# VectorE work of the first chunks moved one chunk on, the folded bias as four matmuls in the last chunk, and the last output tile in two parts

## What was changed

Four edits. (1) In chunk 2 VectorE no longer splits the gate/up weights of chunk 4; it does so in chunk 3, ahead of those of chunk 5. The expert choice moves from chunk 2 to chunk 4, and the router weights' steps from two portions (chunks 3, 4) to four (chunks 4 to 7). (2) The bias moves from chunk 42 to chunk 47. VectorE multiplies the third layer's matrix by the bias column ahead of it (chunks 40, 41), so that four one-column products with a column of ones replace eight and the zero matmul. (3) The final tile of chunk 44 moves behind the loop, and the last tile of all is made as 384 and 128 columns in two banks, evicted by ScalarE and VectorE, stored through two queues. (4) The zeros of the warm-up matmuls are one column, read again and again.

```diff
+SPLIT = 384
-ROW_AT = (38, 39, 40, 41)
+ROW_AT = (38, 38, 39, 39)
+BIAS_TERM_AT = (40, 41)
 FOLD_AT = (40, 41)
-BIAS_AT = 42
+BIAS_AT = ALL - 1
-FINAL_AT = (44,)
-ROUTER_AT = (3, 4)
+PICK_AT = 4
+ROUTER_AT = (4, 5, 6, 7)
...
-        zeros = sb("zeros", [P, P + TN], BF16)
+        zeros = sb("zeros", [P, 1], BF16)
...
-        early_banks = bank_y[0], bank_x, bank_y[0]
-        final_banks = bank_z, bank_y[1], bank_x, bank_y[0]
+        early_banks = bank_y[0], bank_x, bank_z, bank_y[0]
+        final_banks = bank_y[1], bank_x, bank_z, bank_y[0]
...
 # sync
-            for n in range(KT * HALVES):
+            for n in range(KT * HALVES - 1):
                 sp.wait_ge(final_out, KT * HALVES + n + 1)
                 sp.dma_start(outT[1, n % KT, :, half(1 - n // KT)], last_y[n]).then_inc(final_stored, 16)
+            sp.wait_ge(last_out, 1)
+            sp.dma_start(outT[1, KT - 1, :, SPLIT:TN], last_y[KT * HALVES - 1][:, SPLIT:]).then_inc(final_stored, 16)
...
 # gpsimd
+            pool.memset(ones[:], 1.0).then_inc(ones_done, 1)
...
 # scalar
                 if n == 0:
-                    final_result(1, early_banks[0])
-                    final_result(2, early_banks[1])
+                    final_result(0, early_banks[0])
+                    final_result(1, early_banks[1])
+                if n == 1:
+                    final_result(2, early_banks[2])
                 if n == KT:
-                    final_result(3, early_banks[2])
+                    final_result(3, early_banks[3])
                 x1_high(1, *X1_ORDER[n])
...
+            n = KT * HALVES - 1
+            act.wait_ge(final_mm, n + 1)
+            act.activation(last_y[n][:, :SPLIT], final_banks[n][:, :SPLIT], ACT.Identity,
+                           bias=bias_out[:, 1, KT - 1:KT]).then_inc(final_out, 1)
+            act.wait_ge(final_out, KT * HALVES + n + 1)
+            act.dma_start(outT[1, KT - 1, :, :SPLIT], last_y[n][:, :SPLIT]).then_inc(final_stored, 16)
...
 # vector
+                for b in range(BATCHES):
+                    if c == BIAS_TERM_AT[b]:
+                        dve.wait_ge(b12_done, BATCHES)
+                        dve.wait_ge(eye_added, 2 * BATCHES)
+                        dve.tensor_scalar(bias_term[:, b, :], mixed[:, 1, b, 0:HID], b12[:, b, 0:1], None, ALU.mult
+                                          ).then_inc(term_done, 1)
+                        dve.wait_ge(term_done, KT * b + 1)
+                        dve.scalar_tensor_tensor(bias_term[:, b, :], mixed[:, 1, b, HID:], b12[:, b, 1:2],
+                                                 bias_term[:, b, :], ALU.mult, ALU.add).then_inc(term_done, 1)
...
                 recombine(c)
+                if c == PLAIN + 1:
+                    gate_up_low(PLAIN + 2)
                 if c == PLAIN:
-                    gate_up_low(3)
-                if c + 2 < ALL:
+                    gate_up_low(PLAIN + 1)
+                elif c + 2 < ALL:
                     gate_up_low(c + 2)
-                if c == PLAIN:
+                if c == PICK_AT:
                     choose_experts()
...
-                for part in range(2):
+                for part in range(len(ROUTER_AT)):
                     if c == ROUTER_AT[part]:
                         router_weights(part)
...
+            n = KT * HALVES - 1
+            dve.wait_ge(final_mm, n + 2)
+            dve.tensor_scalar(last_y[n][:, SPLIT:], acc[0][1][:, SPLIT:], bias_out[:, 1, KT - 1:KT], None, ALU.add
+                              ).then_inc(last_out, 1)
...
 # tensor
             def bias_products(place):
-                pe.matmul(place[:], zeros[:, 0:P], zeros[:, P:], start=True, stop=False, skip_group_check=True)
                 for b in range(BATCHES):
                     for m in range(KT):
-                        for k in range(KT):
-                            ins = pe.matmul(place[:, b * KT + m:b * KT + m + 1],
-                                            mixed[:, 1, b, k * HID + m * P:k * HID + (m + 1) * P],
-                                            b12[:, b, k:k + 1], start=False, stop=k == KT - 1,
-                                            skip_group_check=True)
+                        ins = pe.matmul(place[:, b * KT + m:b * KT + m + 1], bias_term[:, b, m * P:(m + 1) * P], ones[:],
+                                        start=b == 0 and m == 0, stop=True, skip_group_check=True)
...
             for _ in range(WARM_UP):
-                pe.matmul(bank_y[1][:], zeros[:, 0:P], zeros[:, P:], start=True, stop=True)
+                pe.matmul(bank_y[1][:], zeros[:].to_broadcast([P, P]), zeros[:].to_broadcast([P, TN]), start=True, stop=True)
...
             down(ALL - 2, 0, (1,))
-            final_tile(early_banks[0], 0, 1, 1).then_inc(aux_mm, 1)
+            pe.wait_ge(operand_low, 10)
+            pe.wait_ge(bias_done, BATCHES)
+            final_tile(early_banks[0], 0, 1, 0).then_inc(aux_mm, 1)
             pe.wait_ge(gelu_done[0], ALL)
-            final_tile(early_banks[1], 0, 0, 0).then_inc(aux_mm, 1)
+            final_tile(early_banks[1], 0, 1, 1).then_inc(aux_mm, 1)
             down(ALL - 1, 1)
+            pe.wait_ge(gelu_done[1], ALL)
+            final_tile(early_banks[2], 0, 0, 0).then_inc(aux_mm, 1)
             down(ALL - 1, 0)
-            pe.wait_ge(final_out, 2)
-            final_tile(early_banks[2], 0, 0, 1).then_inc(aux_mm, 1)
+            pe.wait_ge(final_out, 1)
+            final_tile(early_banks[3], 0, 0, 1).then_inc(aux_mm, 1)
             for n in range(KT * HALVES):
-                if n >= 2:
+                if n >= 1:
                     pe.wait_ge(final_out, n + 1)
-                final_tile(final_banks[n], 1, 1 - n // KT, n % KT).then_inc(final_mm, 1)
+                if n < KT * HALVES - 1:
+                    final_tile(final_banks[n], 1, 1 - n // KT, n % KT).then_inc(final_mm, 1)
+            for out, columns in ((final_banks[KT * HALVES - 1], slice(0, SPLIT)), (acc[0][1], slice(SPLIT, TN))):
+                final_tile(out, 1, 0, KT - 1, columns).then_inc(final_mm, 1)
```

More of the change, by code:

```diff
@@ L141, in bass_moe_lora_masked_mixtures @@
         b12 = sb("b12", [P, BATCHES, KT])
+        bias_term = sb("bias_term", [P, BATCHES, HID])
+        ones = sb("ones", [P, 1])
         bias_out = sb("bias_out", [P, BATCHES, KT])
@@ L216, in bass_moe_lora_masked_mixtures @@
         b12_done = sem("b12_done")
+        ones_done = sem("ones_done")
+        term_done = sem("term_done")
         product_done = sem("product_done")
@@ L228, in bass_moe_lora_masked_mixtures @@
         final_stored = sem("final_stored")
+        last_out = sem("last_out")
         block = ctx.enter_context(nc.Block())
@@ L312, in _ @@
                              ).then_inc(stored, 16)
-            for n in range(KT * HALVES):
+            for n in range(KT * HALVES - 1):
                 sp.wait_ge(final_out, KT * HALVES + n + 1)
                 sp.dma_start(outT[1, n % KT, :, half(1 - n // KT)], last_y[n]).then_inc(final_stored, 16)
+            sp.wait_ge(last_out, 1)
+            sp.dma_start(outT[1, KT - 1, :, SPLIT:TN], last_y[KT * HALVES - 1][:, SPLIT:]).then_inc(final_stored, 16)
             sp.wait_ge(stored, 16 * KT * HALVES)
-            sp.wait_ge(final_stored, 16 * KT * HALVES)
+            sp.wait_ge(final_stored, 16 * (KT * HALVES + 1))
         @block.gpsimd
@@ L408, in seed_y @@
                         act.wait_ge(operand_low, 9 + b)
[L409 to L412, removed]
                 act.copy(bank_y[c % 2][:], bank_x[:]).then_inc(seed_done, 1)
@@ L458, in later_layers @@
                         x1_high(0, *X1_ORDER[n])
-                for n, at in enumerate(FINAL_AT):
-                    if c == at:
-                        final_result(n, free_bank(c))
             def final_result(n, place):
                 act.wait_ge(aux_mm, 8 + n)
+                act.wait_ge(bias_done, BATCHES)
                 act.activation(y[:, n, :], place[:], ACT.Identity, bias=bias_out[:, 0, n % KT:n % KT + 1]
@@ L711, in router_weights @@
                     step(dve.reciprocal(prob_sum[:], prob_sum[:]))
+                elif part == 1:
                     for b in range(BATCHES):
@@ L714, in router_weights @@
                     step(dve.reduce_sum(prob_sum[:], top_w[:], AX.X))
[L715 to L721, removed]
+                elif part == 2:
+                    step(dve.reciprocal(prob_sum[:], prob_sum[:]))
+                    for b in range(BATCHES):
+                        step(dve.tensor_scalar(top_w[:, b, :], top_w[:, b, :], prob_sum[:, b:b + 1], None, ALU.mult))
+                else:
+                    scale = 1.0 / MOE_LAYERS
+                    step(dve.tensor_scalar(top_scaled[:], top_w[:], scale, None, ALU.mult))
+                    step(dve.scalar_tensor_tensor(top_w[:], top_w[:], 1.0 - scale, top_scaled[:], ALU.mult, ALU.add))
             def choose_experts():
@@ L902, in fold_products, with final_tile @@
                 ins.then_inc(aux_mm, 1)
```

(23 more changed lines are left out.)

## The computation

```python
x = x + moe(x)        # gated MLP, 1024 inner: shared expert + top 2 of 8, chosen per batch from cond_8
x = x + x @ W1[b] + b1   # W1[b] = W_base + 2 * sum_e cond[b,e] * B_e A_e   (LoRA mixture)
x = x + x @ W2[b] + b2   # W2[b] = mask2 * sum_g cond[b,g] * weight2_g
x = x + x @ W3[b] + b3   # W3[b] = mask3 * sum_g cond[b,g] * weight3_g
```

## The kernel as it stood

| | us |
|---|---|
| time, median of 3 (lowest, highest) | 393.96 (392.58, 394.22) |
| the profiled execution's own time | 392.92 |
| its span | 391.1 |
| TensorE matmul busy | 385.8 (99%) |
| VectorE busy | 317.8 (81%) |
| ScalarE busy | 259.3 (66%) |
| GpSimd busy | 82.4 (21%) |

### Profiler output for the unedited kernel

One profiled execution on the slowest core, in us unless ns is written; L12 is line 12 of the kernel. 1 busy time (PEld: TensorE's weight loads), 2 busy tenths in 40 slices (PEclk: granted clock), 3 DMA queues, 4 the chain that ended last, 5 costly groups with the idle time before them and its releaser, 6 DMA issues.

```text
span 391.1 us, 5869 instructions
## 1 busy us (share of the span) xinstructions
PE 385.8 (99%) x1724; PEld 317.4 (81%) x1724; DVE 317.8 (81%) x501; ACT 259.3 (66%) x471; POOL 82.4 (21%) x148
## 2 busy tenths in 40 slices
PE   8999999999999999999999999999999999999996
PEld 4887888888888888888888888888888888888885
DVE  4998888899899888888978878998997677667653
ACT  6777666767777766665677666577676666556644
POOL 0445212211311311221221122113112221110000
PEclk9999999999999999999999999999999999999999
DMA  5931212312312232221221123222111211100113
GB/s 188 336 109 55 67 42 72 98 48 68 92 58 67 70 107 67 83 94 42 77 72 42 40 55 96 67 67 82 40 40 49 59 58 41 41 15 14 42 54 134
DMA packets 19711, 28.83 MB, mean 74 GB/s; under 512 B 2656, under 2 KB 9184, under 8 KB 19680
## 3 DMA queue, kind: packets, MB, share of 16 engines
q1 hardware_dynamic: 19248, 27.93, 22.9%
q10 hardware_dynamic: 432, 0.53, 0.4%
HBM read 26.36 MB, written 2.10 MB: 73 GB/s over the span
## 4 chain that ended last, share of the span: by engine, by line
PE 91%; DMA 3%; SPq 3%; DVE 1%; issue 1%; POOL 0%; ACT 0%; POOLq 0%
PE acc L822 11%; PE acc L824 11%; PE acc L823 11%; PE gate L824 11%; PE gate L823 11%; PE gate L822 11%; PE up_even L824 4%; PE up_odd L824 4%; PE up_even L823 4%; PE up_odd L823 4%; PE up_even L822 4%; PE up_odd L822 4%; DMA gu_raw<-w_gate_up 2%; DMA x<-xT 1%; SPq L300 1%
## 5 line engine op out<-in xcount | busy, mean ns | idle before, releaser
L389 ACT ACTIVATE gelu<-gate 128x512 f32<-128x512 f32 x96 | 58.2, 607 | 55.2 <-PE gate L824 55.1
L334 POOL TENSOR_TENSOR gu_raw<-gu_raw 128x256 f32<-128x256 f32 x46 | 34.9, 759 | 257.7 <-DVE h_low L604 240.9
L822 PE MATMUL acc<-h_high,dn_high 128*128 128x512 f32 x192 | 75.0, 391 | 0.6 <-DVE h_low L604 0.5
L823 PE MATMUL acc<-h_high,dn_low 128*128 128x512 f32 x192 | 74.8, 389 | 0.0
L824 PE MATMUL acc<-h_low,dn_high 128*128 128x512 f32 x192 | 74.7, 389 | 0.0
L823 PE MATMUL gate<-xb_high,gu_low 128*128 128x512 f32 x190 | 73.9, 389 | 0.0
L824 PE MATMUL gate<-xb_low,gu_high 128*128 128x512 f32 x190 | 73.9, 389 | 0.0
L822 PE MATMUL gate<-xb_high,gu_high 128*128 128x512 f32 x190 | 73.9, 389 | 0.0
L610 DVE TENSOR_TENSOR gate<-gate,t 128x512 f32<-128x512 f32 x46 | 32.2, 700 | 31.8 <-ACT p L425 31.8
L575 DVE TENSOR_TENSOR gu_low<-gu_raw,gu_high 128x896 fp32r<-128x896 f32 (+1 forms) x48 | 52.3, 1090 | 0.5
L374 ACT CAST gu_high<-gu_raw 128x896 fp32r<-128x896 f32 x46 | 44.4, 964 | 0.3 <-POOL gu_raw L337 0.3
(11 more groups left out here) (154 smaller groups left out, 674.0 us busy)
## 6 DMA issues: line engine op xcount, KB each, us to landing
gu_raw<-w_gate_up SPq DMA_DIRECT2D x48, 256.0 KB, 2.7
dn_raw<-w_down SPq DMA_DIRECT2D x48, 128.0 KB, 2.0
g<-mix SPq DMA_DIRECT2D x16, 256.0 KB, 2.9
x<-xT SPq DMA_DIRECT2D x2, 512.0 KB, 6.8
outT<-y SPq DMA_DIRECT2D x4, 256.0 KB, 2.0
x<-xT ACTq DMA_DIRECT2D x2, 256.0 KB, 4.4
x<-xT SPq DMA_DIRECT2D x2, 256.0 KB, 4.7
m<-masks SPq DMA_DIRECT2D x1, 512.0 KB
```

The source lines that it names most:

```text
L334: step(pool.tensor_tensor(gu_raw[:, s, E1:E3 + 1, :], gu_raw[:, s, U1:G0 + 1, :], gu_raw[:, s, U0:U0 + 1, :].to_broadcast([P, 2, P]), ALU. ...
L389: act.activation(gelu[:, t, :], (bank_x, bank_z)[t][:], ACT.Gelu_apprx_tanh).then_inc(gelu_done[t], 1)
L822: pe.matmul(out, w_high, v_high, start=start, stop=False, skip_group_check=True)
L823: pe.matmul(out, w_low, v_high, start=False, stop=False, skip_group_check=True)
```

## Timing with the edit

The kernel needs nearly the same time, 0.49% less.

The changed kernel takes 391.16 us (median of 6 runs, 390.73 to 392.79) against 393.87 us before (6 runs): ratio 0.9951, 95% interval 0.9935 to 0.9968. Timed a second time, on another occasion, it took 390.94 us against 393.15 us, ratio 0.9947 (0.9932 to 0.9962). The profiled execution took 391.07 us with a span of 389.0 us. Read to the hundredth, as the two traces keep them, the spans are 391.14 and 388.96 us: 2.18 us less.

What follows compares the result with a forecast made beforehand. TensorE was taken to bound the kernel, at 7.48 us per chunk without waits. Savings of 1.11 us (first chunks) and 0.98 (bias), 0 at the end, make -2.1; with 0.2 kept back, 393.96 becomes 392.1 us, range 390.9 to 393.4.

Steps and rivals of the forecast that it cites:

- 0.2 kept back for new waits: Whole kernel: 0.2 us held back from the summed saving of 2.1 us, for small new waits.
- All 1.11 us of the first chunks' waits come back: Three periods at 22.99-46.54 us: they take 23.55 us, 1.11 over 3 x 7.48, and all of it is regained.
- One weight split and the expert choice leave this stretch: Same three periods, where VectorE is late: one of two splits and the expert choice go out, giving the 1.11 us.
- The spread router steps make no new stall: Chunks 4 to 7: spreading the router's steps there adds no term to the sum beyond 0.2 us for small new waits.
- The bias saves 0.98 us: Bias products on TensorE: 1.93 us becomes about 0.95 with four products and no zero matmul, 0.98 saved.
- The end cancels out: Last tile: narrow matmuls cost 0.37 us more, the eviction 0.4 us less, so the net is 0.
- The stronger way to a slower kernel: Router stalls in chunks 5 to 7 +1.1, first gaps only halved, narrow matmuls +1.0: 394.5 us; chance of slower 0.04.

## Afterwards

### Why the prediction was right

Forecast: 393.96 becomes 392.1 us, from 1.11 us in the first chunks, 0.98 in the bias, nothing at the end, 0.2 kept back for new waits. Measured: 391.16 us against 393.87, the ratio 0.9951; the profiled spans differ by 2.18 us. The time lay in the range, and nearly on the border between "faster by 0.5%" and "the same" on which the chances were set. The main cause is two savings of the same size, 1.11 us each in the trace: TensorE no longer waits for VectorE in chunks 3 and 4, and it runs eight bias pieces instead of a zero matmul and sixteen. With VectorE's old schedule of the first chunks put back, the kernel took 392.19 us, 1.1 us more than the changed one by the ratios to the kernel before (1.25 by the medians, 392.19 against 390.94); with the zero matmul and eight bias products put back, 392.16 us, 1.4 us more by the ratios (1.2 by the medians). That the sum came out so close is in part luck: the bias gave 0.13 us and the end 0.23 us more than forecast, while a later arrival of x took 0.18 us and chunks 5 to 8 took 0.08.

- *All 1.11 us of the first chunks' waits come back.* Right in the trace: from chunk 2 to chunk 5 it went from 23.55 to 22.44 us, three times 7.48. Of four profiles with this VectorE schedule three show 22.44 to 22.46 us and one 23.23, for another wait: the weights came 0.9 us later, and TensorE waited for a gelu that stood behind their split on ScalarE. Right in mechanism too: with the old schedule TensorE waited for VectorE's low half of the hidden activations in chunks 3 and 4 again, for 0.39 and 0.24 us.
- *One weight split and the expert choice leave this stretch.* This reading was wrong, and the number did not suffer: the split moved from chunk 2 only into chunk 3 and the choice into chunk 4, both inside the stretch. Only the later router steps left it; VectorE's busy time there fell by 1.9 us (20.53 to 18.63). Putting the split back alone cost 0.18 us in the trace; putting the expert choice and the router steps back alone cost 0.8 us of time, since chunk 3 then carried two splits and the router's first portion. It is VectorE's sum in each chunk that counts. The two edits are not equals: moving the split gains little unless the router steps move too, while the moved choice and router steps without the moved split keep most of the saving. No run takes the choice and the router steps apart.
- *The spread router steps make no new stall.* Nearly: chunks 5 to 8 together took 0.08 us longer than before, in a second profile of the changed kernel 0.03 us. With the router steps put back, the chunks of that stretch took 7.48 us each where the changed kernel needed up to 7.52. The 0.2 us kept back for new waits was more than these cost. Whether the wait of the one profile with 23.23 us is new, or the kernel before falls into it too at times, no run shows.
- *The bias saves 0.98 us.* It saved 1.11. The mis-sized term is what remains: four products were taken as half of a group that lasts 1.84 us, plus rounding, 0.95 us. But a group's duration holds the completion of its last piece, which the next matmul does not wait for: the group of 1.84 us from 331.51 ends at 333.35, the next matmul began at 333.22. From start to start, the zero matmul and sixteen pieces took 1.93 us, the eight pieces 0.81.
- *The end cancels out.* Close: it gained 0.23 us in the trace (4.76 to 4.53 us from the last tile's first matmul to the end of the span), and with the last tile whole it was 4.76 us again and the kernel took 391.12 us against 390.94, a difference within the scatter. TensorE's part grew by 0.33 us (from 1.56 to 1.89 us until the last eviction starts; 0.37 was forecast), the eviction shrank from 0.69 to 0.35 us, so these two cancel. The rest is the store, which the sum had left out: from its issue to the end 2.26 us for 128 columns, 2.49 for 512. The Trainium skill, in "TensorE: Matmul & The Clock Gate", section "LDWEIGHTS (loading the stationary operand)", gives the nanoseconds of a load as its columns divided by 1.2, which makes an estimate of 107 ns for 128 columns; the trace agrees in spacing: narrow matmuls, each with a load of its own, follow each other at 0.10 to 0.11 us whether they have 128 columns or one (only behind the last 384-column matmul came one at 0.06 us). With 256 columns it was 0.119 us, so a part of 128 columns is hardly sooner through than one of 256.
- *The stronger way to a slower kernel* (router stalls of 1.1 us, half of the first gaps left, narrow matmuls at full price) did not occur in any of its parts.

What no run settles: the medians of the first occasion differ by 2.7 us, those of the second by 2.2, the ratios give 1.9 and 2.1, the traces 2.2. The 0.5 us by which the first of these lies above the others is smaller than the scatter of the kernel before, whose six runs spread over 1.6 us.

### What to carry to other kernels

In a kernel whose main engine is 99% busy, look for the few periods that are longer than the steady one: their sum is the prize, and the helper engine's total work in each such period, not one instruction, decided it here; when work is moved one period on, the work already there has to move too. Count tiny matmuls by their number, from start to start, and not by columns: each took 0.10 to 0.11 us here, with one column or 128. Splitting the last tile shortened the final eviction by 0.34 us and lengthened TensorE's part by 0.33: what was left is the 0.23 us of the smaller last store.

### What the runs showed of the hardware that was not expected

The weight sums on GpSimd and the weight split on VectorE slow each other when they meet. A GpSimd sum over 128 columns takes 0.46 us alone and took 1.19 to 1.27 us when it began during the split. The split itself takes 1.08 us alone. It took 1.56 and 1.37 us when it began while a sum was running, and that sum then kept its usual length: the one that started first was not slowed. With the expert choice and the router steps put back, the split began 0.14 us ahead of a sum, kept its 1.08 us, and the sum took 1.27. The changed kernel shows both in a row:

```profile
24.50 0.74 POOL L345 TENSOR_TENSOR gu_raw<-gu_raw 128x256 f32<-128x256 f32 x1
24.64 1.56 DVE L590 TENSOR_TENSOR gu_low<-gu_raw,gu_high 128x896 fp32r<-128x896 f32 x1
25.32 1.20 POOL L347 TENSOR_TENSOR gu_raw<-gu_raw 128x128 f32<-128x128 f32 x1
```

VectorE's hidden product does the same: it took 0.98 us in the kernel before, where it began at 27.73 us beside a sum that had begun at 27.70, and 0.69 us with the old schedule put back, where no sum ran. The Trainium skill, in "GPSIMD Engine Reference", section "2. Architecture", states that GpSimd's physical read and write port to SBUF are shared with VectorE; the trace fits this, but no run here took the two apart.

With that, a transfer that lands 0.9 us later (23.62 instead of 22.72 us), so that one more of its sums fell into the split (1.19 instead of 0.46 us), made TensorE wait 0.7 us in a kernel that otherwise does not wait there: two profiles of one and the same kernel gave 23.23 and 22.44 us for the same three periods. A single profile's span is thus uncertain by more than half of either saving.
